# Cross attention and int8 FFN on 8 cores: gates on VectorE, products in two blocks, paired maxima, a reshaped last tile

## What was changed

- The gate multiplication of every chunk is on VectorE, read straight from PSUM; the copy on ScalarE and the multiplication on GpSimd are gone.
- The gate products of a chunk are one block after the next chunk's first turned tile, the up products one block after its second. Before, they were spread over its four tiles.
- Tiles 6 to 15 have their maxima taken in pairs, one reduction for two tiles.
- The last 64 rows are loaded with gate on partitions 0 to 63 and up on 64 to 127 (two DMAs), so their maximum, rounding and transposes work on 128x1024.
- The maxima of tiles 3 and 4 are taken amid the second layer norm; `params` is loaded from ScalarE's queue.
- `h` of chunks 2 and 3 comes ahead of tile 18's and tile 20's maxima, both last gates follow the first `Wd` maximum, `h` of the last two chunks and the scale come ahead of the third. Two down products follow the third `Wd` tile.
- The last slice of the last `Wd` tile is rounded by VectorE.

```diff
@@ -51,8 +51,7 @@
     SLOT = 2 * D + 2 * PAD
     CI = 4
     CTX_CHUNK = 3
-    W_BEFORE_Q = 3
-    POOL_GATES = 3
+    W_BEFORE_Q = 4
     LAST = KD - 1
     DP = I + PAD
     assert D == 2 * BANK and SK == D and KD == KS and D % PAIR == 0 and I % 2 == 0
@@ -170,6 +169,15 @@
         def w_floats(i):
             return w_slot[slot_of(i)][0:rows(i), PAD:PAD + 2 * D]
 
+        w_last = w_slot[slot_of(IT - 1)][0:2 * I_LAST, PAD:PAD + D]
+        w_last_padded = w_slot[slot_of(IT - 1)][0:2 * I_LAST, PAD - 1:PAD + D]
+
+        def pair_padded(i):
+
+            s = slot_of(i)
+            group, first = ((w_slots, 0) if s < WS_OWN else (early_slots, WS_OWN) if s < WS_RING else (late_slots, WS_RING))
+            return group[:, s - first:s - first + 2, PAD - 1:PAD - 1 + 2 * (D + 1)].rearrange("p s (n d) -> p s n d", n=2)
+
         def last_chunk_in(floats):
 
             return min((floats - 1) // (KD * BANK), NCH - 1)
@@ -210,7 +218,6 @@
         w_maxed, w_coef, w_rounded = sem("w_maxed"), sem("w_coef"), sem("w_rounded")
         tp_filled, tp_emptied = sem("tp_filled"), sem("tp_emptied")
         row_filled, row_read = sem("row_filled"), sem("row_read")
-        gate_copied = sem("gate_copied")
         gate_mm, up_mm, gate_lin, gate_act, silu_made = (sem("gate_mm"), sem("up_mm"), sem("gate_lin"),
                                                          sem("gate_act"), sem("silu_made"))
         h_made, h_maxed, m2_step, h_coef = (sem("h_made"), sem("h_maxed"), sem("m2_step"),
@@ -267,14 +274,17 @@
                 elif i >= WS_RING:
 
                     sp.wait_ge(c_rounded, 2 * (i - WS_RING) + 2)
-                sp.dma_start(w_floats(i), wgu_d[i * P:i * P + rows(i), :, :].rearrange("i n d -> i (n d)"))\
-                    .then_inc(w_in[slot_of(i)], 16)
+                if i < IT - 1:
+                    sp.dma_start(w_floats(i), wgu_d[i * P:(i + 1) * P, :, :].rearrange("i n d -> i (n d)"))\
+                        .then_inc(w_in[slot_of(i)], 16)
+                else:
+                    for n in range(2):
+                        sp.dma_start(w_last[n * I_LAST:(n + 1) * I_LAST, :], wgu_d[i * P:I, n, :]).then_inc(w_in[slot_of(i)], 16)
 
             def load_ctx(b):
                 sp.dma_start(ctx_pair[b], ctx_d[b * PAIR:(b + 1) * PAIR, :].rearrange("(p e) d -> p (e d)", e=2))\
                     .then_inc(ctx_in[b], 16)
 
-            sp.dma_start(prm[:, :], prm_d).then_inc(prm_in, 16)
             sp.dma_start(x_t[:, :], x_in_d).then_inc(x_in, 16)
             load_ctx(0)
             load_w(0)
@@ -331,16 +341,13 @@
                 pool.wait_ge(w_coef, i + 1)
                 if i >= WQ:
                     pool.wait_ge(tp_filled, turn_no["w", i - WQ] + 1)
+                if i == IT - 1:
+                    pool.tensor_scalar(w_int[0:2 * I_LAST, i % WQ, 0:D], w_last, w_inv[0:2 * I_LAST, i, 0:1], Q_MAX7,
+                                       ALU.mult, ALU.mult).then_inc(w_rounded, 2)
+                    return
                 for n in range(2):
                     pool.tensor_scalar(w_int[0:rows(i), i % WQ, n * D:(n + 1) * D], w_floats(i)[:, n * D:(n + 1) * D],
                                        w_inv[0:rows(i), i, n:n + 1], Q_MAX7, ALU.mult, ALU.mult).then_inc(w_rounded, 1)
-
-            def gate(c):
-                cols = chunk_cols(c)
-                pool.wait_ge(gate_copied, c + 1)
-                pool.wait_ge(row_read, row_no["w", c, 0] + 1)
-                pool.tensor_tensor(g_buf[:, c % 2, 0:cols], g_buf[:, c % 2, 0:cols], w_rows[:, c % 2, 0, 0:cols], ALU.mult)\
-                    .then_inc(gate_lin, 1)
 
             def weigh_silu(c):
                 cols = chunk_cols(c)
@@ -367,10 +374,10 @@
                 finish_ctx(k)
             for i in range(1, IT):
                 round_w(i)
-                if i >= 2 * PER - 1 and i % PER == PER - 1 and i // PER - 1 < POOL_GATES:
-                    gate(i // PER - 1)
-                if i >= 2 * PER and i % PER == 1:
-                    weigh_silu(i // PER - 2)
+                if i >= 2 * PER - 1 and i < 4 * PER and i % PER == PER - 1:
+                    weigh_silu(i // PER - 1)
+                if i == IT - 4:
+                    weigh_silu(NCH - 3)
                 if i == IT - 3:
                     for j in range(4):
                         set_d_pad(j)
@@ -386,11 +393,6 @@
                 for g in range(len(parts)):
                     round_d(j, g)
 
-            pool.wait_ge(d_coef, KD)
-            pool.wait_ge(tp_filled, turn_no["d", LAST - 2, len(parts) - 1] + 1)
-            pool.tensor_scalar(d_int[:, LAST % 2, last_cols(2)], d_stage[LAST][:, last_cols(2)], d_inv[:, LAST:KD], Q_MAX7,
-                               ALU.mult, ALU.mult).then_inc(d_last_rounded[2], 1)
-
             cols = slice(d_groups[0][0] * P, d_groups[0][1] * P)
             pool.wait_ge(y0_copied, 1)
             pool.wait_ge(row_read, row_no["d", 0] + 1)
@@ -408,6 +410,15 @@
 
             def empty_w(i):
                 i0 = i % PER * P
+                if i == IT - 1:
+                    n = turn_no["w", i]
+                    act.wait_ge(tp_filled, n + 1)
+                    for g in range(2):
+                        dst = wT[i // PER][:, g, :, i0:i0 + I_LAST].rearrange("p (b e) i -> p b e i", e=2)
+                        src = turned(n, DB)[:, :, :, g * I_LAST:(g + 1) * I_LAST]
+                        ins = nc.scalar.activation(dst, src, ACT.Copy)
+                    ins.then_inc(tp_emptied, 1)
+                    return
                 empty(("w", i), wT_pairs[i // PER][:, :, :, i0:i0 + rows(i)], 2 * DB, rows(i))
 
             def empty_d(j, g):
@@ -421,13 +432,6 @@
                 nc.scalar.activation(ctx_int[:, k % CI, :], ctx_pair[k // 2][:, k % 2 * D:(k % 2 + 1) * D], ACT.Identity,
                                      bias=prm[:, 3:4], scale=cst[:, 1:2]).then_inc(c_rounded, 1)
 
-            def copy_gate(c):
-                cols = chunk_cols(c)
-                act.wait_ge(gate_mm, c + 1)
-                if c > 1:
-                    act.wait_ge(h_made, c - 1)
-                nc.scalar.activation(g_buf[:, c % 2, 0:cols], gate_up[c][:, 0, 0:cols], ACT.Copy).then_inc(gate_copied, 1)
-
             def read_rows(what, dst):
                 n = row_no[what]
                 act.wait_ge(row_filled, n + 1)
@@ -449,6 +453,7 @@
                 g = g_buf[:, c % 2, 0:cols]
                 nc.scalar.activation(g, g, ACT.Silu, scale=s_act[:, 0:1]).then_inc(gate_act, 1)
 
+            nc.scalar.dma_start(prm[:, :], prm_d).then_inc(prm_in, 16)
             act.wait_ge(cst_made, 1)
 
             nc.scalar.activation(table[:, :], cst[:, 9:10], ACT.Sqrt)
@@ -480,8 +485,8 @@
             act.wait_ge(ln2_squared, 1)
             nc.scalar.activation(norm2[:, 1:2], norm2[:, 0:1], ACT.Sqrt, bias=cst[:, 9:10],
                                  scale=(1.0 + RMS_EPS) / D).then_inc(ln2_root, 1)
-            empty_w(1)
-            empty_w(2)
+            for i in range(1, W_BEFORE_Q):
+                empty_w(i)
             act.wait_ge(q_coef, 1)
             nc.scalar.activation(q_int, yw[:, :], ACT.Copy, scale=q_scale[:, 0:1]).then_inc(q_rounded, 1)
             empty(("q",), qT[:, :, :].rearrange("p (b e) t -> p b e t", e=2), DB)
@@ -492,12 +497,10 @@
                 empty_w(i)
                 if r == 0:
                     read_gate_rows(c)
-                if r == 1 and c < POOL_GATES:
-                    copy_gate(c)
-                if r == 2 or i == IT - 1:
+                if r == 1:
                     read_up_rows(c)
-                if r == 3:
-                    silu(c)
+                    if c < NCH - 2:
+                        silu(c)
             read_gate_rows(NCH - 1)
             silu(NCH - 2)
             read_up_rows(NCH - 1)
@@ -561,6 +564,22 @@
             dve.wait_ge(prm_step, 7)
             nc.vector.tensor_tensor(cst[:, 7:8], cst[:, 5:6], cst[:, 6:7], ALU.mult).then_inc(prm_step, 1)
 
+            def weights_pair(i):
+                dve.wait_ge(w_in[slot_of(i)], 16 * uses_to(i))
+                dve.wait_ge(w_in[slot_of(i + 1)], 16 * uses_to(i + 1))
+                nc.vector.tensor_reduce(w_amax[:, i:i + 2, :], pair_padded(i), AX_X, ALU.max,
+                                        apply_absolute_value=True).then_inc(w_maxed, 2)
+                dve.wait_ge(w_maxed, i + 2)
+                nc.vector.reciprocal(w_inv[:, i:i + 2, :], w_amax[:, i:i + 2, :]).then_inc(w_coef, 2)
+
+            def weights_last():
+                i = IT - 1
+                dve.wait_ge(w_in[slot_of(i)], 16 * (uses_to(i) + 1))
+                nc.vector.tensor_reduce(w_amax[0:2 * I_LAST, i, 0:1], w_last_padded, AX_X, ALU.max,
+                                        apply_absolute_value=True).then_inc(w_maxed, 1)
+                dve.wait_ge(w_maxed, i + 1)
+                nc.vector.reciprocal(w_inv[0:2 * I_LAST, i, 0:1], w_amax[0:2 * I_LAST, i, 0:1]).then_inc(w_coef, 1)
+
             def weights(i):
```

(84 more changed lines are left out.)

## What the kernel has to compute

```python
x = x + fq(layernorm(x), s1, z1) @ fq(ctx, s2, z2)     # fq: quantised to 0..255; x (2,512,1024), ctx (2,1024,1024)
y = layernorm(x)
y = y * rsqrt(mean(y * y) + 1e-6) * rmsnorm_weight
q, s = quant_act(y)              # rowwise: s = max|y| / 127, q = round(y / s)
Wgq, wsg = quant_w(Wg)           # (2752, 1024), one scale for each row
Wuq, wsu = quant_w(Wu)
h = silu(q @ Wgq.T * s * wsg.T) * (q @ Wuq.T * s * wsu.T)
q2, s2 = quant_act(h)            # needs the maximum of all 2752 columns
Wdq, wsd = quant_w(Wd)           # (1024, 2752)
x = x + q2 @ Wdq.T * s2 * wsd.T
```

## Baseline

| what | value |
|---|---|
| time, median of 2 | 144.88 us (144.18 to 145.58) |
| the profiled execution's own time | 144.51 us |
| its span, slowest core | 143.0 us (cores 139.9 to 143.0) |
| granted TensorE clock, cores | 0.815 to 0.850 |
| busy | VectorE 102.9, ScalarE 96.9, GpSimd 94.0, TensorE 82.1 us |
| moved | 39.21 MB |
| chain that ended last, by engine | DMA 25%, TensorE 19%, GpSimd 16%, VectorE 14%, issue 12%, ScalarE 8% |

### Profiler output for the unedited kernel

One profiled execution on the slowest core, in us unless ns is written; L12 is line 12 of the kernel. 1 busy time (PEld: TensorE's weight loads), 2 busy tenths in 40 slices (PEclk: granted clock), 3 DMA queues, 4 the chain that ended last, 5 costly groups with the idle time before them and its releaser, 6 DMA issues.

```text
span 143.0 us, 2266 instructions; the slowest of 8 cores (139.9 to 143.0 us)
## 1 busy us (share of the span) xinstructions
PE 82.1 (57%) x649; PEld 53.3 (37%) x655; DVE 102.9 (72%) x123; ACT 96.9 (68%) x90; POOL 94.0 (66%) x101
## 2 busy tenths in 40 slices
PE   0401765566004698648497474539961448999390
PEld 0300212123002555425354233224550246999380
DVE  1162603366889999989998986699899899997502
ACT  4207886723793879999779785906465399689950
POOL 4000559298008989999999799267663999987700
PEclk9999999968555559999869999975899555599998
DMA  4799999999999999999999999999999999400031
GB/s 20 199 291 335 328 332 323 351 337 321 325 360 323 319 353 332 332 332 319 358 328 323 342 355 175 358 360 305 300 350 330 313 315 316 151 2 7 0 110 39
DMA packets 6140, 39.21 MB, mean 274 GB/s; under 512 B 816, under 2 KB 1072, under 8 KB 2096
## 3 DMA queue, kind: packets, MB, share of 16 engines
q1 hardware_dynamic: 6128, 39.07, 84.4%
HBM read 38.54 MB, written 0.52 MB: 273 GB/s over the span
## 4 chain that ended last, share of the span: by engine, by line
DMA 25%; PE 19%; POOL 16%; DVE 14%; issue 12%; ACT 8%; SPq 3%; DVEq 0%; POOLq 0%; ACTq 0%
DMA w_words<-ctx 15%; POOL w_int L335 11%; DMA wdT<-w_gate_up 10%; DVE w_amax L569 10%; PE y_acc L835 5%; PE tp L742 4%; PE gu L816 3%; ACT wdT L407 3%; POOL w_slots L355 2%; PE row_ps L775 2%; PE gu L835 2%; ACT q2T L407 2%; SPq L274 1%; PE gu L795 1%; PE y_acc L795 1%
## 5 line engine op out<-in xcount | busy, mean ns | idle before, releaser
L407 ACT ACTIVATE w_words<-tp 128x2048 bf16<-128x2048 int8 (+1 forms) x22 | 40.4, 1839 | 15.0 <-PE tp L742 15.0
L569 DVE TENSOR_REDUCE w_amax<-w_slots 128x2 f32<-128x2050 f32 x12 | 27.5, 2288 | 14.6 <-DMA w_slots<-w_gate_up 14.6
L335 POOL TENSOR_SCALAR w_int<-w_slots,w_inv 128x1024 int8<-128x1024 f32 x24 | 26.5, 1122 | 9.1 <-DVE w_inv L572 8.8
L742 PE MATMUL tp<-ident,w_int 128*128 128x128 f16 (+1 forms) x176 | 18.1, 238 | 20.4 <-POOL w_int L335 20.4
L742 PEld LDWEIGHTS tp<-ident,w_int 128*128 128x128 f16 (+1 forms) x176 | 12.6, 107 | 32.0 <-issue 30.8
L407 ACT ACTIVATE wdT<-tp 128x1536 bf16<-128x1536 int8 (+2 forms) x15 | 19.1, 1332 | 6.2 <-PE tp L742 6.2
L355 POOL TENSOR_SCALAR w_slots<-w_words,d_inv 128x1536 int8<-128x1536 f32 (+1 forms) x14 | 19.5, 1411 | 0.9 <-DVE d_inv L673 0.5
L323 POOL TENSOR_SCALAR wdT<-wdT 128x1024 bf16<-128x1024 uint8 x8 | 8.3, 1044 | 17.5 <-ACT wdT L421 17.2
L658 DVE TENSOR_REDUCE d_amax<-w_words 128x1 f32<-128x2753 f32 x6 | 18.1, 3017 | 0.0
L335 POOL TENSOR_SCALAR w_int<-wdT,w_inv 128x1024 int8<-128x1024 f32 (+1 forms) x12 | 13.2, 1118 | 5.7 <-DVE w_inv L572 5.7
L742 PE MATMUL tp<-ident,w_slots 128*128 128x128 f16 (+1 forms) x99 | 10.2, 258 | 10.6 <-POOL w_slots L355 6.1
(11 more groups left out here) (107 smaller groups left out, 133.1 us busy)
## 6 DMA issues: line engine op xcount, KB each, us to landing
w_slots<-w_gate_up SPq DMA_DIRECT2D x12, 1024.0 KB, 19.6
w_words<-w_down SPq DMA_DIRECT2D x6, 1376.0 KB, 21.8
wdT<-w_gate_up SPq DMA_DIRECT2D x5, 1024.0 KB, 22.0
w_words<-ctx SPq DMA_DIRECT2D x4, 1024.0 KB, 15.7
w_words<-w_gate_up SPq DMA_DIRECT2D x4, 1024.0 KB, 26.0
w_words<-w_down SPq DMA_DIRECT2D x2, 688.0 KB, 16.8
w_words<-w_down SPq DMA_DIRECT2D x4, 344.0 KB, 18.0
x_t<-x SPq DMA_DIRECT2D x1, 512.0 KB, 5.8
```

The lines of the kernel that those rows point to most:

```text
L335: pool.tensor_scalar(w_int[0:rows(i), i % WQ, n * D:(n + 1) * D], w_floats(i)[:, n * D:(n + 1) * D], w_inv[0:rows(i), i, n:n + 1], Q_MAX7, ...
L407: nc.scalar.activation(dst, turned(n, blocks, width, dt), ACT.Copy, bias=bias).then_inc(tp_emptied, 1)
L569: nc.vector.tensor_reduce(w_amax[0:rows(i), i, :], with_pads, AX_X, ALU.max, apply_absolute_value=True).then_inc(w_maxed, 1)
L742: last = nc.tensor.transpose(tp[0:cols, n % TPS, b * P:b * P + part], words[:, at:at + cols], ident16[0:part, 0:part])
```

## Forecast, written ahead of the run

The weight stream was taken to set the pace to 91 us, then VectorE and lastly ScalarE's last slice. That slice 2.6 us sooner, plus a little from loading x earlier, gave 144.9 - 2.9 = 142.0 us, range 139.4 to 145.2.

## Measured

The kernel now needs 6.5% more time.

The change makes the kernel slower: 154.32 us median (153.52 to 156.0) against 144.72 us (144.18 to 145.58), ratio 1.0655, interval 1.0621 to 1.0689. The profiled execution took 154.24 us with a span of 152.7 us. VectorE was busy for 104.7 us (102.9 before), so its work hardly grew; ScalarE and GpSimd had less of it (95.2 and 88.9 us; 96.9 and 94.0 before).

The account below looks back on a forecast made before the run.

Parts of the forecast that it names:

- VectorE's added work: On VectorE ahead of tile 20: three gates at 0.69, about 2.1 us, and h of chunks 2 and 3, 1.4 us each.
- 2 us of savings: On VectorE ahead of tile 20: perhaps 1 us by pairs and 1 us by filling the layer norm's gaps.
- the 2.28 us gap: VectorE's longest wait for the stream of weights, ahead of tile 20; claimed to be filled by the added work.
- the maximum of tile 20: On VectorE, near the end of the weight stream: expected about 1 us later than 90.73.
- the wait for the gate of chunk 5: VectorE, ahead of the second down maximum: waits for TensorE until about 104, giving back some 2 us gained before it.
- The scale of h is known 2 to 3 us earlier: In the tail: the scale no longer follows the third down maximum, so down products start earlier.
- The queues of ScalarE and TensorE are drained sooner: Behind the down products: queues empty when the last tile comes; ScalarE's last slice starts near 132 instead of 134.62, 2.6 us.
- the last tile's maximum halved: On VectorE, the reshaped last tile ahead of the down tiles: its maximum falls from 2.27 to about 1.2 us.
- the strongest way to the other side: VectorE, by more gates and stalls, falls 4 us behind the weights: 146 us; slower by over 2% had 0.10.

## Review

### Why the prediction was wrong

The forecast was 142.0 us with 46% for a gain over 2% and 10% for a loss over 2%; the kernel took 154.32 us, 6.6% slower, far outside the range of 139.4 to 145.2.

In what follows a down maximum is VectorE's maximum of one tile of `Wd`, the scale of h is that of `q2`, a gate is the multiplication of a chunk's gate product by its row scales, and lengths from the first down maximum to the end are medians over the eight cores. The experiments were runs of the changed kernel with parts of it put back.

**The main cause is the order of work on the engines, each of which takes its instructions in turn.** The change puts h of the chunks 0 to 3 nearly one chunk sooner on VectorE, and adds gates there, so VectorE stops at results of TensorE and GpSimd that used to be finished when it came to them. Behind the stop stand maxima of tiles that have landed: on the slowest core none of them waits for a load from 45 us on. Without them GpSimd has nothing to round and TensorE nothing to turn, which makes the next product late too. In the tail two further orders hold the end: on VectorE both last gates stand ahead of the second down maximum and the third one behind the scale of h, and on TensorE two down products stand ahead of the next turn. With all these orders put back, the gates of chunks 0 to 2 off VectorE, and the products spread again, the kernel took 143.50 us (ratio to before 0.9956), though paired maxima, the reshaped last tile, the maxima amid the norm and the other moves were still in it. So those parts are not the loss. This is shown for the moves together, and of their shares for some only.

**The step that failed first: VectorE's added work was counted, its waits were not.** The prediction added 2.1 us of gates and 2.8 us of h, took off 2 us of savings and the 2.28 us gap, and expected the maximum of tile 20 (of the 22 of `Wg` and `Wu`) about 1 us late. It came at 97.04 us instead of 90.73. VectorE stood still 1.08, 1.61 and 1.96 us ahead of the gates of chunks 1 to 3 and 1.56 us ahead of h of chunk 3. The trace of the kernel before could have warned: there VectorE waited at most 0.47 us ahead of any h or gate on any core, with h of a chunk made about a chunk after its product. With h alone put back to its old places, the kernel took 150.92 us, 3.4 us less (2.8 by the ratios 1.0655 and 1.0462); with the gates of chunks 0 to 2 off VectorE as well, 149.60 us, which isn't clear of the noise beside it. The first is the largest part found by a single move.

**The tail: the wait for the gate of chunk 5 was foreseen, that for the gate of chunk 4 was not.** The prediction had the gate of chunk 5 at about 104 us and the fourth down maximum at 113.3 to 114.3. VectorE waited 3.30 us for the product of chunk 4's gate, ahead of which h of chunk 3 no longer stood, and 2.40 us for that of chunk 5, whose gate ended at 111 us; the fourth down maximum started at 121.65. With h back in its old places the wait ahead of chunk 4's gate was 0.6 us. With VectorE's order in the tail put back alone, the scale of the last tile of `Wd` came 2.9 us sooner, counted from the first down maximum, while the kernel stayed at 154.18 us.

**"The scale of h is known 2 to 3 us earlier" was wrong in sign.** It came at 118.35 us against 113.28, since the late products outweighed the maximum of 3.0 us that no longer stood ahead of it. That maximum now stands behind the scale, and the scale of the last tile of `Wd` came 20.6 us behind that of h instead of 17.3 (medians).

**"The queues of ScalarE and TensorE are drained sooner" was wrong.** This was the whole gain of the forecast. Two down products in a row took 4.85 us, at the lower clock level, ahead of the next turn; ScalarE idled 3.23 us, and its last slice started at 142.19 us instead of the forecast 132. From the scale of h to that slice it took 23.9 us instead of 20.2 (medians). Two limits hold it there, ScalarE's queue behind the two products and VectorE's down maxima, now 3.3 us later: with the products one by one alone it took 23.6 us, with VectorE's order alone 23.5, with both back 21.6. Behind the slice another 1.6 us went to the clock: the last 44 matmuls took 4.25 us instead of 2.63. With the down products one by one the kernel took 151.99 us, 2.3 us less (1.5 by the ratios), and the last 44 took 2.63 us on every core; nearly all of that gain lies there.

**What was right:** the last tile's maximum halved (1.22 us, 2.27 before), and the strongest way to the other side was the true one, VectorE falling behind by its stalls. It was priced at 4 us and 146 us, and the chance of a loss over 2% was put at 10%; by the last maximum VectorE fell 8.4 us behind.

**What stays open.** The tail lost 6.5 us in all: 1.2 from the first down maximum to the scale of h, 3.7 from there to ScalarE's last slice, 1.6 behind it. Both tail orders put back with everything else as changed gave 45.0 us from the first down maximum to the end, 3.4 of the 6.5, while the time (152.46 us, ratio 1.068, interval 1.057 to 1.078) did not confirm a gain. The other 3 us came back only when h, gates and products were put back as well. About 1.8 of them lie ahead of the scale of h, where VectorE still waited 3.2 us (median) for the gate of chunk 4 in that run and not at all with everything put back. The rest isn't explained. The blocks of products weren't tried apart from the early h in the good order, so their share between 149.60 and 143.50 us is argued from the traces only: the first down maximum started at 97.0 and 97.3 us, with and without them, and behind that point the two programs issue the products of the last two chunks alike.

### What to carry to other kernels

When an operation moves to another place in an engine's order, price what it waits for at that place and what stands behind it, not its duration: h made nearly a chunk sooner added no work and cost about 3 us. An engine that works in written order and feeds others should reach for a result only well after it is due, as the kernel before did. And where two limits stand side by side, undo both before judging: either tail order put back alone left ScalarE's last slice within 0.4 us of where it was, counted from the scale of h, and both together moved it by 2.3 us.

### What the runs showed of the hardware

TensorE's lower clock was a part of the loss where another engine waited for TensorE's block, and nothing to be seen where none did. In the changed kernel the cores of one execution show it: where the gate block of chunk 1 took 2.62 us (core 0), VectorE waited 0.16 us for it, and where it took 3.54 us (core 7), 1.08 us. From that gate to the first down maximum it took 34.3 us on core 0, whose next two gate blocks took 5.7 us together, and 35.7 us on core 3, where they took 7.1. With the gates off VectorE and h later, the granted clock from 63 to 91 us was 0.80 to 0.87 and the blocks still stood; with all orders back it was 0.94 on five cores, 0.87 on one and 0.80 and 0.81 on two. Yet the first down maximum started within 0.3 us of the same time (medians), and the two cores at 0.80 and 0.81, at 96.2 and 97.3 us, were no later than the others (95.9 to 98.1).

At the end, where TensorE is the last link, the lower clock costs outright: 44 matmuls of 128 columns took 4.25 us, most of them at the lower level, after an idle time of 2.72 us and a few transposes. They took 2.63 us at the upper one after 1.32 us in the run with the down products one by one, and after 2.24 us in the kernel before. The Trainium skill, "TensorE: Matmul & The Clock Gate", section "Wait — 56ns, not 53.3ns?", gives 426.7 ns from start to start for 512 columns at the lower level and 215.7 ns at the upper. The trace agrees at both: in a slow block of eight, which takes 3.62 us, the weight loads start 0.43 us apart, and a fast block takes 1.89 us, of which the last matmul has 0.38, so that seven steps share 1.51 us, 0.216 us each.
